# Graph attention over gathered neighbour rows: x stored beside the key and value rows of half of the nodes

**Profile.** The page is one execution under the profiler, slowest core; times in us unless marked ns, Lnnn a source line. Parts: engine busy times, 40 slices in busy tenths (PEclk is TensorE's granted clock), DMA queues, the critical chain, the costliest instruction groups (busy, mean ns, idle before and its releaser), DMA issues. The chain is left out here.

```text
span 515.5 us, 5410 instructions
## 1 busy us (share of the span) xinstructions
PE 403.9 (78%) x1568; PEld 233.0 (45%) x1582; DVE 317.4 (62%) x801; ACT 164.6 (32%) x481; POOL 237.3 (46%) x226
## 2 busy tenths in 40 slices
PE   5989999969989998787699229488697792299970
PEld 2334443323334443364457117366475571177660
DVE  1116043251521436777998999698986974999930
ACT  2222222211223320033235103435355361223680
POOL 2000000000056025775068778788787777787320
PEclk9989999988989999799799759979899898679996
DMA  9999999999999999999996503897678784767010
GB/s 294 402 413 403 404 413 410 350 364 409 407 409 355 370 394 412 404 407 407 405 348 216 176 7 96 268 308 229 215 239 273 238 301 168 240 187 251 27 40 14
DMA packets 55119, 150.46 MB, mean 292 GB/s; under 512 B 14942, under 2 KB 20062, under 8 KB 55088
## 3 DMA queue, kind: packets, MB, share of 16 engines
q1 hardware_dynamic: 25376, 69.35, 35.2%
q0 software_dynamic: 20640, 59.90, 34.3%
q10 hardware_dynamic: 9072, 20.84, 10.4%
HBM read 137.64 MB, written 21.25 MB: 308 GB/s over the span
## 5 line engine op out<-in xcount | busy, mean ns | idle before, releaser
L469 POOL DMA_INDIRECT arena<-kv_table,near x114 | 126.2, 1107 | 61.2 <-issue 33.2
L545 PE MATMUL bank<-w,xT 128*128 128x512 f32 x256 | 118.5, 607 | 1.5 <-DMA w<-in_L_gnn_Wks_dram 1.5
L598 PE MATMUL bank<-ident,arena 128*128 128x128 f32 x456 | 65.6, 303 | 59.3 <-DVE arena L1042 59.1
L433 POOL DMA_INDIRECT order_table<-rec,rank x32 | 33.0, 1031 | 150.2 <-DVE rank L948 140.8
L598 PEld LDWEIGHTS bank<-ident,arena 128*128 128x128 f32 x456 | 59.2, 158 | 66.8 <-issue 62.4
L996 DVE TENSOR_TENSOR row<-arena,bank 128x1024 f32<-128x1024 f32 (+5 forms) x34 | 65.8, 1936 | 20.3 <-DMA arena<-kv_table,near 14.7
L521 PE MATMUL bank<-arena,digit 128*128 128x512 bf16 x242 | 65.6, 410 | 12.0 <-DVE arena L861 11.3
L861 DVE TENSOR_TENSOR arena<-arena,ident 128x128 f32<-128x128 f32 x32 | 9.3, 290 | 105.2 <-DMA arena<-in_adj_dram 105.2
L583 PE MATMUL bank<-w,xT 128*128 128x512 f32 x128 | 67.2, 651 | 5.5 <-DVE lg L1027 4.5
L545 PEld LDWEIGHTS bank<-w,xT 128*128 128x128 f32 x256 | 47.9, 197 | 50.3 <-issue 49.8
L1042 DVE TENSOR_TENSOR arena<-arena,pr 128x1536 f32<-128x1536 f32 (+2 forms) x48 | 67.0, 1424 | 1.1
(11 more groups left out here) (87 smaller groups left out, 338.7 us busy)
## 6 DMA issues: line engine op xcount, KB each, us to landing
arena<-in_adj_dram SPq DMA_DIRECT2D x128, 512.0 KB, 18.9
kv_table<-row ACTq DMA_DIRECT2D x32, 512.0 KB, 7.5
row_x<-in_x_dram ACTq DMA_DIRECT2D x31, 128.0 KB, 7.0
arena<-kv_table,near POOLq DMA_INDIRECT x114, 5.5
w<-in_L_gnn_Wks_dram SPq DMA_DIRECT2D x2, 256.0 KB, 4.1
w<-in_L_gnn_Wvs_dram SPq DMA_DIRECT2D x2, 256.0 KB, 5.0
w<-in_L_gnn_Wqs_dram SPq DMA_DIRECT2D x2, 256.0 KB, 17.7
wo_sb<-in_L_gnn_Wo_dram SPq DMA_DIRECT2D x1, 512.0 KB, 7.4
```

The source lines that it names most:

```text
L433: nc.gpsimd.indirect_dma_start(order[:, :], bass.IndirectOffsetOnAxis(ap=rank[:, i:i + 1], axis=0), rec[:, i, :], None).then_inc(order_out ...
L469: nc.gpsimd.indirect_dma_start(gathered(t)[:, a, :], None, kv[:, :], bass.IndirectOffsetOnAxis(ap=near[:, place, 1 + a:2 + a], axis=0), bo ...
L545: last = nc.tensor.matmul(banks[KV + 2 * (n % 2) + j][:], xT[:, n % 2, c, :], w[:, c, j * HK:(j + 1) * HK], start=(c == 0), stop=(c == DC ...
L598: last = nc.tensor.matmul(banks[OT_PS[t % 2]][:, k * P:(k + 1) * P], v[:, a, HK + k * P:HK + (k + 1) * P], ident[:], start=(a == 0 and k = ...
```

**Starting point.**

| | before |
|---|---|
| median of 3 runs | 517.09 us (516.56 to 519.72) |
| profiled execution | 517.27 us, span 515.5 us |
| busy PE, DVE, ACT, POOL | 403.9, 317.4, 164.6, 237.3 us |
| mean DMA rate over the span | 292 GB/s |
| indirect gathers of key and value rows (L469) | 114 |
| indirect scatters of results (L476) | 32 |

**Task.**

```python
adj = maximum(adj, eye(n))
keys = einsum('nj,hjk->hnk', x, Wks)      # queries and values likewise
atts = einsum('hqk,hmk->hqm', queries, keys) / key_dim ** 0.5
atts = softmax(atts - 1e16 * (1 - adj), axis=-1)
y = einsum('hqm,hmk,hko->qo', atts, values, Wo)
out = layernorm(x + y)
```

**Modification.** The table in DRAM becomes `kvx_table`. Rows of the second half of the nodes are 5 KB and begin with the node's x, which four DRAM-to-DRAM copies put there during the projections; rows of the first half stay at 4 KB. The diagonal is taken out of the adjacency tile (before it was put in), and a node's own row is gathered first, by itself, two tiles ahead of the other rows (`fetch_self`, then `fetch_others`). For tiles 16 to 31 the own row brings x along, and the separate gather of x is gone; for tiles 0 to 7 the x gathers are issued before the key and value rows are awaited (before: tiles 0 to 3). All of row, x, weights and arena share one space of 159 KB in a partition, in which a tile's room is planned in units of 1 KB. Packs of adjacency tiles stand one projection later, and the order of TensorE's work in a step of the second stage is another.

```diff
-            return [t for t in range(EARLY) if n == (1 + 5 * t // 4 if t < GT else 21 + 2 * (t - GT))]
+            return [t for t in range(EARLY) if n == (2 + 5 * t // 4 if t < GT else 22 + 2 * (t - GT))]
...
+            for c in range(X_COPIES):
+                pool.wait_ge(xT_ps, 5 * c + 1)
+                part = slice(c * HALF // X_COPIES, (c + 1) * HALF // X_COPIES)
+                nc.gpsimd.dma_start(wide[part, 0:D], x[HALF:, :][part, :]).then_inc(x_copied, 16)
             write_order(0)
             read_order(0)
...
+            for t in range(X_FIRST):
+                if t == X_FIRST // 2:
                     pool.wait_ge(xT_ps, T)
+                fetch_x(t)
+            pool.wait_ge(x_copied, 16 * X_COPIES)
+            for b in range(4):
+                pool.wait_ge(rows_out[b], 16 * (T // 4))
+
+            def fetch_self(t):
...
+                pool.wait_ge(near_ok, 4 * (t // GT) + 4)
                 pool.wait_ge(adj_used, SCANNED[t])
-                if ROOM[t][1]:
-                    pool.wait_ge(pv_ps, ROOM[t][1])
+                if max(ROOM[t][1], t - RING + 1) > 0:
+                    pool.wait_ge(pv_ps, max(ROOM[t][1], t - RING + 1))
+                if X_FIRST <= t < GT:
+                    fetch_x(t)
+                if t < GT:
+                    nc.gpsimd.indirect_dma_start(gathered(t)[:, 0, :], None, kvx[:, :], own_kv).then_inc(self_in[t % RING], 16)
+                else:
+                    nc.gpsimd.indirect_dma_start(with_x(t), None, kvx[:, :], own).then_inc(self_in[t % RING], 16)
+
+            def fetch_others(t):
+
+                for a in range(1, CAP[t]):
+                    nc.gpsimd.indirect_dma_start(gathered(t)[:, a, :], None, kvx[:, :],
+                                                 bass.IndirectOffsetOnAxis(ap=rec[:, ORDER[t], a:a + 1], axis=0),
+                                                 bounds_check=PIECES - 1, oob_is_err=False).then_inc(kv_in[t % RING], 16)
...
-            asked = 0
-            for t in range(SIDES):
-                fetch_x(t)
-                asked += 1
-            rows_stored()
+            for t in range(SELF_AHEAD):
+                fetch_self(t)
             for t in range(T + LAG):
+                if t + SELF_AHEAD < T and not GT - SELF_AHEAD <= t < GT:
+                    fetch_self(t + SELF_AHEAD)
                 if t < T:
-                    fetch(t)
-                while asked <= ahead(t):
-                    fetch_x(asked)
-                    asked += 1
+                    fetch_others(t)
+                if t == GT - 1:
+                    for later in range(GT, GT + SELF_AHEAD):
+                        fetch_self(later)
...
-                nc.tensor.matmul(banks[Y_PS][:, 0:D], ident[:], xq(t), start=True, stop=False)
+                for c in range(DC):
+                    nc.tensor.matmul(banks[Y_PS][:, c * P:(c + 1) * P], xT[:, t % SIDES, c, :], ident[:],
+                                     start=(c == 0), stop=False, is_transpose=True)
...
             for v in range(T + 1):
                 if v == SORT_AT:
                     places(1)
                 if v:
                     accumulate(v - 1)
+                if v + 2 < T:
+                    turned(v + 2)
                 if late_tile(v) is not None:
                     pack(late_tile(v))
+                if v:
+                    project_sum(v - 1)
                 if v + 2 < T:
                     query(v + 2)
-                if v + 3 < T:
-                    turned(v + 3)
-                if v:
-                    project_sum(v - 1)
```

More of the change, by code:

```diff
@@ L44, in graph_attention_resnorm_kernel @@
     LIMITS = [(0, 1, 12), (1, 3, 5), (3, 6, 4), (6, 10, 3), (10, 15, 2), (15, 16, 1)]
+    WIDE = 2 * HK + D
     ORDER = [15, 12, 7, 13, 3, 10, 2, 9, 11, 0, 14, 5, 4, 8, 1, 6] + [GT + i for i in (2, 11, 12, 8, 4, 3, 10, 13, 1, 0, 5, 6, 14, 9, 7, 15)]
@@ L52, in graph_attention_resnorm_kernel, with scanned_from @@
     BUFFERS = 8
+    BUFFER = [(t - 2) % BUFFERS if t < FIRST_LATE else BUFFERS - 2 + t % 2 for t in range(T)]
     PARTS = 4
-    BUFFER = [t % BUFFERS if t < FIRST_LATE else t % 2 for t in range(T)]
     USES = [BUFFER[:t + 1].count(BUFFER[t]) for t in range(T)]
     LAST_USE = [max([e for e in range(t) if BUFFER[e] == BUFFER[t]], default=-1) for t in range(T)]
-    SLOTS = 25
-    MORE = 8
+    PIECE = 6
+    UNITS = 159
+    POOL = UNITS * D
+    SLOT_UNITS = 2 * HK // D
+    FIRST_UNIT = PIECE * HK // D
+    ADJ_0 = POOL - BUFFERS * N
+    EARLY_UNITS = UNITS - 2 * N // D
     MORE_FROM = 12
-    PER = N // (2 * HK)
+    X_FIRST = 8
+    X_COPIES = 4
+    SELF_AHEAD = 2
+    ROW_UNITS = 4 * SLOT_UNITS
     def rooms():
-        user = [-1] * (SLOTS + MORE)
+        user = [-1] * UNITS
+        for i in range(X_FIRST // 2):
+            user[ROW_UNITS + i] = X_FIRST // 2 + i
         plan = []
         for t, c in enumerate(CAP):
[L69 to L72, removed]
+            size = 1 + c * SLOT_UNITS
+            n = UNITS if t >= MORE_FROM else EARLY_UNITS
+            a = min(range(FIRST_UNIT, n - size + 1), key=lambda a: (max(user[a:a + size]), a))
+            plan.append((a, max(user[a:a + size]) + 1))
+            user[a:a + size] = [t] * size
         return plan
     ROOM = rooms()
[L77 to L83, removed]
+    assert all(ROOM[t][1] <= max(t - 2, 0) for t in range(T))
+    def scanned_from(a, b):
+        return max([t for t in range(T) if a * D < ADJ_0 + (BUFFER[t] + 1) * N and b * D > ADJ_0 + BUFFER[t] * N], default=-1) + 1
+    SCANNED = [scanned_from(ROOM[t][0], ROOM[t][0] + 1 + CAP[t] * SLOT_UNITS) for t in range(T)]
     WEIGHED = 3
@@ L100, in graph_attention_resnorm_kernel @@
     HALF = N // 2
-    kv = nc.dram_tensor("kv_table", (N, 2 * HK), fp32, kind="Internal").ap()
+    PIECES = HALF * SLOT_UNITS + HALF * (SLOT_UNITS + 1)
+    kvx = nc.dram_tensor("kvx_table", (PIECES, D), fp32, kind="Internal").ap()
     order = nc.dram_tensor("order_table", (N, 1 + NEAR), i32, kind="Internal").ap()
@@ L115, in graph_attention_resnorm_kernel @@
         ident = sb("ident", [P, P])
+        others = sb("others", [P, P])
         digit = sb("digit", [P, DIGITS, P], bf16)
@@ L124, in graph_attention_resnorm_kernel @@
         nodes = sb("nodes", [P, T], i32)
-        w = sb("w", [P, DC, 3 * HK])
+        w = sb("w", [P, DC, HK])
         wo_sb = sb("wo_sb", [P, HC, D])
         eps = sb("eps", [P, 1])
[L129 to L132, removed]
+        space = sb("space", [P, POOL])
+        xT = sb("xT", [P, SIDES, DC, P])
         keys = sb("keys", [P, BATCH, SEGS * 8], i32)
@@ L151, in graph_attention_resnorm_kernel @@
         near = sb("near", [P, T, 1 + NEAR], i32)
-        mask = sb("mask", [P, T, NEAR])
+        mask = sb("mask", [P, T, 1 + NEAR])
         crowd = sb("crowd", [P, 2 * len(BATCHES)])
@@ L156, in graph_attention_resnorm_kernel @@
         flag = sb("flag", [P, 1], i32)
-        spent = row[:].rearrange("p b c -> p (b c)")
-        prod = spent[:, 0:PIECE * HK].rearrange("p (a c) -> p a c", c=HK)
-        later_x = spent[:, (SIDES - 1) * 2 * HK:].rearrange("p (u d) -> p u d", d=D)
+        prod = space[:, 0:PIECE * HK].rearrange("p (a c) -> p a c", c=HK)
+        row = space[:, 0:SIDES * 2 * HK].rearrange("p (b c) -> p b c", c=2 * HK)
+        row_x = space[:, SIDES * 2 * HK:SIDES * WIDE].rearrange("p (b d) -> p b d", d=D)
+        w_kv = space[:, SIDES * WIDE:SIDES * WIDE + DC * 2 * HK].rearrange("p (c k) -> p c k", c=DC)
+        assert SIDES * WIDE + DC * 2 * HK <= ADJ_0
         lg = sb("lg", [P, SIDES, CAPS[0], H])
@@ L166, in graph_attention_resnorm_kernel @@
         oT_sb = sb("oT_sb", [P, HC, P])
+        own_row = sb("own_row", [P, T, 1], i32)
         joined_sb = sb("joined_sb", [P, RESULTS, D])
@@ L174, in graph_attention_resnorm_kernel @@
         shift = sb("shift", [P, SIDES, 1])
[L176 to L179, removed]
+        logits = space[:, POOL - 2 * N:POOL - N]
+        kT = space[0:KD, POOL - N:POOL]
+        spare = space[:, 0:POOL - 2 * N]
         taken = [0]
@@ L214, in graph_attention_resnorm_kernel @@
         wk_in = sem("wk_in")
+        x_copied = sem("x_copied")
+        x_alone = [sem(f"x_alone{i}") for i in range(RING)]
         wv_in = sem("wv_in")
@@ L227, in graph_attention_resnorm_kernel @@
         ident_ok = sem("ident_ok")
+        others_ok = sem("others_ok")
         before_zero = sem("before_zero")
@@ L278, in graph_attention_resnorm_kernel @@
         kv_in = [sem(f"kv_in{i}") for i in range(RING)]
-        xq_in = [sem(f"xq_in{i}") for i in range(RING)]
+        self_in = [sem(f"self_in{i}") for i in range(RING)]
         given = [sem(f"given{i}") for i in range(RESULTS)]
@@ L322, in graph_attention_resnorm_kernel, with with_x @@
         adj_v = adj.rearrange("(t p) (h m) -> t h p m", p=P, h=2)
-        kv_v = kv.rearrange("(t p) c -> t p c", p=P)
+        bare = kvx[0:HALF * SLOT_UNITS, :].rearrange("(n a) d -> n (a d)", a=SLOT_UNITS)
```

(133 more changed lines are left out.)

2 lines of the change are left out of this document (removed).

**Forecast.** It took VectorE to bound what a quicker GpSimd can give, the gain capped by VectorE's 19.7 us of waits. 517.1 - 16 (gain) + 2 (copies of x) = 503 us, with 491 to 517 us in 8 of 10 cases.

**Outcome.** Run time went up by 6.3%.

The changed kernel takes 550.45 us (median of 4 runs, 547.21 to 552.42), the kernel before 517.49 us (median of 4): a ratio of 1.0632, 95% interval 1.0591 to 1.0674. The profiled execution took 551.33 us, its span 549.4 us. GpSimd's busy time did fall, from 237.3 to 217.0 us; no other engine's moved by more than 3 us. The loss is waiting.

The account below looks back on a forecast made before the run.

Parts of the forecast that it names:

- GpSimd paces the second stage, and sixteen x gathers fewer and four moved ahead take 25 us out of its stream: Second stage, GpSimd's queue: 20 x gathers dropped or moved ahead, at 1.27 us each, free about 25 us.
- The one long pause, 17.82 us, waits for room: Second stage, GpSimd's indirect DMAs: issued back to back, with one long pause of 17.82 us waiting for room in the arena.
- The gain: 16 of the 19.7 us that VectorE waits for rows and for the list: Second stage, VectorE: waits of 14.7 us for rows and 5.0 us for the list cap the gain; about 16 us expected.
- 2 us for the copies of x, as TensorE paces that stretch: Copies of x, DMA engines full: 2.1 MB more is 5.5 us, about 2 us reaching the end because TensorE paces too.
- The later packs and four more x gathers just fit the 9.2 us wait for the stores: GpSimd's 9.2 us wait for the stores: four x gathers (5.1 us) and later packs (about 4 us) just fit.
- The slower side: two further pauses of 17.82 us, 538 us: Own rows two tiles ahead wait for room, holding back the awaited tile's rows: 538 us; slower by over 1%: 0.10.

**Why the prediction was wrong.**

The main cause of the 33 us lost is an order of issue, worth 22 to 24 of them: the change put the wait for the room of tile t+2 ahead of the rows of tile t in GpSimd's program, and GpSimd issues nothing while it waits. With the two the other way round the changed kernel took 526.7 instead of 550.4 us; with only that early wait added to the kernel before, it took 540.4 instead of 518.2 us. The Trainium skill, in "PSUM — Partial Sum Buffer", section "Engine vs sequencer instructions", says that GpSimd's queue is a strict FIFO. The trace agrees: in the 37.54 us before tile 9's first gather nothing else is issued, though the two rows of tile 7, for which VectorE then waits 8.07 us, have their room.

- *GpSimd paces the second stage, and sixteen x gathers fewer and four moved ahead take 25 us out of its stream.* The gathers went: its busy time fell by 20 us. The step that failed is the next one, which took this as time that VectorE gets back, up to the 19.7 us that it waits. It counted how much GpSimd issues and not in which order. VectorE's wait for rows, which was to shrink from 14.7 us, became 30.2 us.
- *The one long pause, 17.82 us, waits for room.* It was read as a price that could be paid again. It was a pause with nothing urgent behind it: by then all rows of tiles 7 and 8 were out. It ends when the sums of tile 4 are done, and nothing in the change makes these earlier, so asking two tiles sooner makes the wait longer, with more behind it: 28.21 us with the early wait alone added to the kernel before. In the changed kernel it is 37.54 us, because tile 4's sums also came 13.3 us later there. The diff, the plan of rooms and the row of that pause hold what was needed to see it.
- *The gain: 16 of the 19.7 us that VectorE waits for rows and for the list.* The mechanism exists, smaller and elsewhere. Take as lag how much later than in the kernel before VectorE's first product of a tile starts. With the other rows issued first, it falls from 19.3 us at tile 12 to 7.7 us at tile 25, so 11.6 us of waiting are saved in the second half. But the list did not come sooner: VectorE waits 15.2 us for it there and 16.2 us in the changed kernel, against 5.0 us before. With the other rows first the sort's writes start at 310.5 us, 11.7 us after its ranks are ready, behind own rows and x gathers up to tile 13; in the kernel before they started 1.5 us after. That step, 11.1 us of lag between tiles 11 and 12, costs what the second half saves.
- *2 us for the copies of x, as TensorE paces that stretch.* The DMA engines pace it too: their share there is 1.02 before and after, and VectorE's last wait before tile 0 is for an adjacency tile to land (3.39 us before, 5.39 us after). The copies alone, added to the kernel before, cost 4 us (522.2 against 518.2). The Trainium skill says in "Trainium Kernel Development and Optimization", section "Key Constraints", that DMAs issued from SP, ACT and POOL all run on the same 16 DMA engines; the trace agrees in so far as copies issued by GpSimd delayed a stage that waits for tiles loaded by SyncE.
- *The later packs and four more x gathers just fit the 9.2 us wait for the stores.* They did not show: with the packs back in their place the changed kernel took 548.6 instead of 550.4 us, with overlapping intervals. This step held.
- *The slower side: two further pauses of 17.82 us, 538 us.* This was the mechanism, named, with one chance in ten for all slower outcomes. Its price was low by 12 us. GpSimd's waits for earlier tiles' sums, nearly all for room, grew by 67.8 - 18.4 = 49.4 us and not by 35.6, and the 19.7 us that it took off as saved came back only to 3.3 us (the lag falls from 38.0 us at tile 12 to 34.8 at tile 31), while the late list added 12.1 us of lag between tiles 11 and 12 (25.9 to 38.0). That last step is no part of what the order costs: with the other rows first it is still 11.1 us.

Early room wait, copies and later packs together, added to the kernel before, make 545.5 us, 27 of the 33 us lost. The other 6 us are not settled. The list's wait, 10.5 us there and 16.2 us in the changed kernel, differs by about as much, which would point to the own rows ahead of the sort, but no run isolated it, and TensorE's new order of work was not tried alone either. Writing the sort one tile earlier, with the other rows first, took 527.2 against 526.7 us and only moved the wait to tile 11.

**What to carry to other kernels.**

Before moving a load ahead in an in-order queue, list for every load what it waits for and what stands behind it; a prefetch may wait only where nothing behind it is wanted sooner. If nothing makes that room free sooner, asking for it sooner only holds back what stands behind, and saved instructions need not make up for it: here 20 us less of issuing went with 33 us more in all. A pause in the profile is cheap or dear by what is behind it, so its length in the kernel before is no price for it elsewhere.

**What the runs showed of the hardware.**

- A pause of 34.7 us in GpSimd's queue gave VectorE no wait for rows at tiles 7 to 9, and one of 37.5 us, in the same kernel with one step of the program turned round, gave it 8.1 us at tile 7 alone: the difference was whether tile 7's two gathers, of about 1 us each to issue, stood behind it or ahead.
- Copies of 2.1 MB from DRAM to DRAM, while the DMA engines were full (a share of 1.02), cost the kernel 4.0 us (522.2 against 518.2, interval 2.6 to 6.1 us). An estimate from the 383 GB/s of that stretch, 5.5 us, lies inside.
